# Attention and depthwise convolution on eight cores: VectorE's probability sums as tensor_reduce, sums in groups of 4 and 8, first half head by head

## The chip, the cores and the metric

The kernel runs on the 8 cores of one Trainium2 chip; each core computes two of the 16 images, and the cores exchange nothing. The metric is the device time of the slowest core in microseconds.

## The reference

All arrays are float32; the input has 16 images of 384 channels and 32x32 pixels.

```python
# layer 0
x = x + attention(group_norm(x), qkv_w, proj_w, proj_b)
# layer 1
x = x + depthwise_conv_11x11(group_norm(x), kernels(weight_coord, radius, weights))
...
def attention(x, ...):                 # 1024 tokens, 12 heads of 32
    q, k, v = split(x @ qkv_w.T)
    attn = softmax(q @ k.T * 32 ** -0.5)
    return (attn @ v) @ proj_w.T + proj_b
```

The group norm has 32 groups of 12 channels. The 11x11 kernels of layer 1 are sums of four tent functions, weighted for each channel.

## The kernel before

**Tiles and loops.** The 12 heads are taken in three groups of 4 (HG), so there are six groups over the two images (index a). A group's 1024 queries are taken in two halves of 512 (index x, 12 halves in all), a half's keys in 8 tiles of 128 (index u = 8x + t, 96 steps). TensorE computes, for each step and head, the scores of 128 keys against 512 queries (`scores`, line 864), ScalarE their exponential into `probs`, a ring of 4 steps (line 1056), and TensorE multiplies them with the values into `acc_o` (`pv`, line 876), four heads side by side in narrow column groups. So that the exponential is stable, each half first needs the maximum of every query's scores: `smax` (line 845) computes the scores the other way round, 32 tiles a half, and VectorE reduces each (`maximum`, line 1272); the result is negated, turned by TensorE (`max_rows`), copied by VectorE (`max_copy`) and written by a transfer into row 96 of the queries' buffer `qp`. From then on every score comes with its maximum subtracted. Queries and keys are held as a high and a low part, and `pack` copies them from `stage_q` and `stage_k` into `qp` and `kp`, six transfers a head.

**The sums.** The denominators are sums of the probabilities over the keys. GpSimd and VectorE add a half's 8 steps elementwise, two heads (128x1024 elements) in one instruction (`add_up`, line 666), and TensorE multiplies the total with ones into `acc_d` (`den`, line 888). `DEN_GROUPS` says over how many steps one total runs (8), `SUM_HOMES` where it lies: in `probsum`, or in the front of `y_first` while that is free (up to the fifth half), in turns. `by_pool` and `DVE_HELPS` say which adds are VectorE's: the second pair of heads in steps 2, 5 and 7 of a half of the first image, in steps 5 and 7 of the second's, and all adds of the last half. ScalarE may overwrite a ring place only when `pv` and the adds have read it (`wait_summed`).

**Around it.** `qk` and `values` are the projections of the input, three matmuls for each product of split parts; `proj` is the output projection. Layer 1 runs through `repeat` (ScalarE), `turn` (TensorE), `turn_out` (VectorE) and `conv` (TensorE, line 928) in 24 chunks an image. Six banks of PSUM go round between all kinds of tiles.

**The order.** Every engine's queue is fixed when the kernel is built. `plan` lists all jobs with a cost in us, a due time in steps and what they come after; `Work.order` plays this through and lets each free engine take, of the jobs that are ready, the one that is due first. The convolution of the first image is due from step 66 on, one chunk in each 1.7 steps (`CONV_FROM`, `CONV_PACE`). An engine executes its queue strictly in order and waits at semaphores. Weights come in four parts (`W_PARTS`); VectorE computes the low parts of the first two, GpSimd of the others. For the first group the copies of heads 0 and 2 are issued by SyncE, those of heads 1 and 3 by ScalarE, first the first half of the tokens of all heads, then the second. The maxima of a half are taken for all heads against the first 512 keys, then against the others.

Of the kernel before, what the change touches and what calls it, by code (L numbers as in the profile page):

```python
# [36 lines left out]
DEN_GROUPS = [(8,)] * HALVES  # L37
# [4 lines left out]
W_PARTS = ((0, P), (C, C + P), (P, C), (C + P, 3 * C))  # L42
# [54 lines left out]
DVE_HELPS = ((2, 5, 7), (5, 7))  # L97
# [48 lines left out]
def unit(k):  # L146
# [4 lines left out]
    return j, half * MT + tile, keys  # L151


def conv_us(r, k):
    (lo, end), (left, right) = reach_y(r), reach_x(k)
    return .03 + (end - lo) * (right - left) * 4 * COLUMN_US
# [6 lines left out]
TILE_US = QN * COLUMN_US  # L163

# [64 lines left out]
def plan():  # L229
# [5 lines left out]
    def sum_step(u, j):  # L235

        return ("add", u + (u in DEN_FIRST), j // ADD_HEADS)

# [9 lines left out]
    for i in range(len(W_PARTS)):  # L248
        us = (.52, .52, .83, 1.8)[i]
# [7 lines left out]
    put("DVE", ("tent",), 4., 6, [("consts_in",), ("max_copy", 0)])  # L257
# [6 lines left out]
    def qk_due(a, i):  # L264
        return {0: -60, 1: -20, 2: 2, 3: 23, 4: 38, 5: 54}[a] + i

    def qk_piece(a, i, ct):
# [5 lines left out]
        else:  # L273
            after += [("qk", a - 1, 3, CT - 1), ("w_rest", 2), ("w_rest", 3)]
        put("PE", ("qk", a, i, ct), 3 * tile, qk_due(a, i), after, opens=("qk", a, i) if ct == 0 else None)

    for a in range(ALL):
# [9 lines left out]
        for i in range(4):  # L287
            after = [("qk", a, i, CT - 1)]
            if i == 0 and a > 0:
                after += [("pack", a - 1, j, QC - 1) for j in range(HG)]  # L290
            put("ACT", ("qk_hi", a, i), .59, qk_due(a, i) - 1, after)
            put("DVE", ("qk_lo", a, i), .70, qk_due(a, i) - 1, [("qk_hi", a, i)], frees=("qk", a, i))
        for h in range(QC if a == 0 else 1):
            for j in range(HG):
                after = [("qk_lo", a, 1 + 2 * h if a == 0 else 3)]
                after += [("scores", STEPS * (a - 1) - 1, HG - 1)] if a >= 2 else []
                queue = "ACT" if a == 0 and j % 2 else "SP"
                put(queue, ("pack", a, j, h if a == 0 else QC - 1), 3.9, qk_due(a, 3) + .1 * j, after, lag=LAND)
    for b in range(BATCHES):
        for t in range(KT):  # L300
            after = [("xn_rest", b, at) for at in range(XN_PARTS)] + [("w_rest", 2), ("w_rest", 3)]
            due = -10 + t if b == 0 else 43 + t
# [5 lines left out]
    for x in range(HALVES):  # L308
        a, half = divmod(x, QC)
        for n in range(MAX_UNITS):  # L310
            k = half * MAX_UNITS + n
            due = KT * (x - 1) + (n + 1) / HG - MAX_LEAD if x > 0 else -50
            j, _, keys = unit(k)
# [1087 lines left out]
```

## Time and profile before

| | |
|---|---|
| median of 3 runs | 589.31 us (585.98 to 590.05) |
| the profiled execution | 589.34 us, span 587.1 us |
| spans of the cores | 573.8 to 587.1 us |
| TensorE (PE) busy | 532.2 us, 91% |
| VectorE (DVE) busy | 447.4 us, 76% |
| GpSimd (POOL) busy | 367.4 us, 63% |
| ScalarE (ACT) busy | 322.6 us, 55% |

The profile shows the slowest core, core 5. Matmuls are pipelined: one is recorded from its start to its modelled end, so neighbours overlap, and what one costs is the distance between starts. The granted clock is the share of TensorE's full speed that the chip allowed in a stretch. In rows in order of time, the first number is the start, the second the duration of the merged instructions, "x8" their number, and the bracket the idle time of the engine before them with what ended it; "<-issue" means nothing that the profile shows. In grouped rows, the part behind the first bar is the busy time and the mean duration in ns, the part behind the second the idle time ahead of the group.

### The profile page before, as it was taken

To read this page: it belongs to the slowest core of one execution; us is meant where nothing else is said; L and a number is where in the kernel's file an instruction comes from. 1 tells how busy PE (TensorE), PEld (TensorE's weight loads), DVE (VectorE), ACT (ScalarE), POOL (GpSimd) and SP (SyncE) were. 2 spreads that over 40 slices of the span, in tenths; PEclk is the share of its full clock that TensorE was granted. 3 is DMA by queue.
4 is the path that set the end of the run, shared out by engine and by line. 5 is a ranking of instruction groups with operands and counts; after the bars stand their busy time and mean duration, and the time that the engine had idled before them with its cause. 6 is when DMAs were issued, how large, how long until landed. Compare 5 with 4: busy or idle time off the path is not lost.

```text
span 587.1 us, 8372 instructions; the slowest of 8 cores (573.8 to 587.1 us)
## 1 busy us (share of the span) xinstructions
PE 532.2 (91%) x2710; PEld 338.3 (58%) x2710; DVE 447.4 (76%) x662; ACT 322.6 (55%) x538; POOL 367.4 (63%) x172
## 2 busy tenths in 40 slices
PE   0679999959998995999999999999899999997997
PEld 0556955424455452556765654446565665676997
DVE  3768888888868889777766876887979768984554
ACT  1602355847654752566466377956576688415860
POOL 4420068788859794889849938978898991410000
PEclk9988999969998996999999998999999999997999
DMA  8391540010810055100063030450000001000000
GB/s 222 108 224 50 120 96 2 3 53 18 182 37 1 21 125 145 73 2 19 1 138 97 3 109 19 101 133 17 19 34 6 20 18 38 2 18 19 37 37 36
DMA packets 20673, 35.26 MB, mean 60 GB/s; under 512 B 6488, under 2 KB 8984, under 8 KB 20632
## 3 DMA queue, kind: packets, MB, share of 16 engines
q1 hardware_dynamic: 19192, 32.99, 21.3%
q10 hardware_dynamic: 1440, 1.74, 1.4%
q8 instruction: 23, 0.38, 0.3%
q14 instruction: 18, 0.15, 0.1%
HBM read 12.42 MB, written 3.24 MB: 27 GB/s over the span
## 4 chain that ended last, share of the span: by engine, by line
PE 69%; issue 10%; DVE 8%; POOL 6%; ACT 3%; DMA 3%; SPq 1%; POOLq 0%; ACTq 0%; DVEq 0%
PE bank L845 14%; PE acc_o L876 12%; PE bank L864 12%; PE bank L928 10%; PE bank L832 7%; PE bank L817 4%; PE bank L913 4%; POOL probsum L666 4%; PE bank L947 3%; DVE probsum L666 3%; PE acc_d L888 2%; POOL y_first L666 2%; DVE halfmax L1272 2%; DMA y_first<-in_x 2%; DVE y_first L666 1%
## 5 line engine op out<-in xcount | busy, mean ns | idle before, releaser
L1272 DVE TENSOR_REDUCE halfmax<-bank 128x1 f32<-128x512 f32 x384 | 244.9, 682 | 68.3 <-PE bank L845 67.2
L1056 ACT ACTIVATE probs<-bank 128x512 f32<-128x512 f32 x384 | 210.3, 602 | 107.8 <-PE bank L864 103.1
L666 POOL TENSOR_TENSOR probsum<-probsum,probs 128x1024 f32<-128x1024 f32 x86 | 211.7, 2483 | 20.7 <-ACT probs L1056 14.9
L845 PE MATMUL bank<-kp,qp 96*128 96x512 f32 x384 | 161.0, 438 | 16.6 <-DVE halfmax L1272 10.4
L864 PE MATMUL bank<-qp,kp 97*128 97x512 f32 x384 | 154.6, 421 | 1.5 <-DVE y_second L1311 0.5
L845 PEld LDWEIGHTS bank<-kp,qp 96*128 96x128 f32 x384 | 73.8, 195 | 91.8 <-issue 76.3
L876 PE MATMUL acc_o<-probs,v 128*32 128x512 f32 x768 | 104.9, 619 | 0.1
L864 PEld LDWEIGHTS bank<-qp,kp 97*128 97x128 f32 x384 | 72.9, 193 | 44.2 <-ACT probs L1056 12.1
L666 POOL TENSOR_TENSOR probsum<-probs 128x1024 f32<-128x1024 f32 x18 | 42.5, 2380 | 63.9 <-ACT probs L1056 55.6
L928 PE MATMUL bank<-tent,stage_q 128*128 128x196 f32 (+5 forms) x384 | 76.3, 339 | 0.1
L928 PEld LDWEIGHTS bank<-tent,stage_q 128*128 128x128 f32 x384 | 65.9, 194 | 7.8 <-issue 2.5
L666 DVE TENSOR_TENSOR probsum<-probsum,probs 128x1024 f32<-128x1024 f32 x34 | 67.3, 1993 | 2.0 <-ACT probs L1056 1.5
L666 POOL TENSOR_TENSOR y_first<-y_first,probs 128x1024 f32<-128x1024 f32 x18 | 43.9, 2451 | 4.4 <-DVE y_first L666 3.0
L1325 DVE TENSOR_TENSOR stage_q<-bank,stage_k 128x512 f32<-128x512 f32 x48 | 32.7, 684 | 14.6 <-PE bank L913 14.3
L1133 POOL TENSOR_TENSOR attn<-attn,rden 128x512 f32<-128x512 f32 x12 | 16.3, 1356 | 41.3 <-DMA rden<-den_small 25.9
L832 PE MATMUL bank<-xn_hi,w_hi 128*128 128x512 f32 x72 | 31.0, 431 | 5.6 <-ACT xn_hi L978 4.1
L913 PE MATMUL bank<-consts_s,repeats 128*128 128x128 f32 x192 | 33.0, 297 | 3.2 <-ACT repeats L1024 3.0
L913 PEld LDWEIGHTS bank<-consts_s,repeats 128*128 128x128 f32 x192 | 29.5, 206 | 9.7 <-issue 4.6
L876 PEld LDWEIGHTS acc_o<-probs,v 128*32 128x32 f32 x768 | 15.3, 109 | 33.5 <-ACT probs L1056 17.8
L1024 ACT ACTIVATE repeats<-y_first,shift,rstd 128x512 f32<-128x512 f32 x24 | 31.8, 1326 | 4.7 <-PE bank L913 4.7
L1024 ACT ACTIVATE repeats<-y_second,shift,rstd 128x512 f32<-128x512 f32 x24 | 29.1, 1307 | 6.5 <-PE bank L913 6.2
L832 PE MATMUL bank<-xn_lo,w_hi 128*128 128x512 f32 x72 | 30.5, 424 | 0.0
(93 smaller groups left out, 480.1 us busy)
## 6 DMA issues: line engine op xcount, KB each, us to landing
qp<-stage_q SPq DMA_DIRECT2D x60, 128.0 KB, 2.4
kp<-stage_k SPq DMA_DIRECT2D x60, 128.0 KB, 2.4
y_first<-in_x SPq DMA_DIRECT2D x6, 512.0 KB, 6.7
rden<-den_small SPq DMA_DIRECT2D x11, 256.0 KB
attn<-in_x SPq DMA_DIRECT2D x4, 512.0 KB, 4.3
y_second<-in_x SPq DMA_DIRECT2D x3, 512.0 KB, 4.6
probs<-in_wqkv SPq DMA_DIRECT2D x1, 960.0 KB, 12.0
out_y<-y_first SPq DMA_DIRECT2D x3, 272.0 KB, 2.1
```

Source lines behind the costliest of these rows:

```text
L666: e.tensor_tensor(total, before, probs[:, u % PROB_RING, heads, :], ALU.add).then_inc(done, 1)
L817: mm = pe.matmul(ps[:, 0:C], xn[:, ct, t * P:(t + 1) * P], w[:, ct, 2 * C:3 * C], start=(ct == 0 and part == 0), stop=(ct == CT - 1 and pa ...
L832: mm = pe.matmul(ps[:], w[:, ct, col:col + P], xn[:, ct, q:q + QN], start=(ct == 0 and part == 0), stop=(ct == CT - 1 and part == 2))
L845: pe.matmul(ps[:], qp[0:3 * D, s, t // MT, j, t % MT * P:(t % MT + 1) * P], kp[0:3 * D, s, j, keys * QN:(keys + 1) * QN], start=True, stop ...
L864: pe.matmul(ps[:], kp[0:3 * D + 1, s, j, t * P:(t + 1) * P], qp[0:3 * D + 1, s, qc, j, :], start=True, stop=True).then_inc(st_full, 1)
L876: mm = pe.matmul(acc_o[D * j:D * j + D, :], v[:, t, h * D:(h + 1) * D], probs[:, u % PROB_RING, j, :], start=(t == 0), stop=(t == KT - 1), ...
L913: mm = pe.transpose(ps[:, k * P:(k + 1) * P], blocks[:, k], ident_s)
L928: mm = pe.matmul(rows[:, lo - top:end - top, left:right], z[:, (b * CHUNKS + c) % Z_RING, k], tent[:, lo - up:end - up, left - side:right ...
L1024: act.activation(repeats[:, n % REPEAT_RING].rearrange("c p y x k -> c p y k x"), pixels, ACT.Identity, bias=shift[1][:, 0:1], scale=rstd[ ...
L1056: act.activation(probs[:, u % PROB_RING, j, :], banks[BANK["scores", u, j]][:], ACT.Exp, scale=SCALE).then_inc(exp_done, 1)
L1272: dve.tensor_reduce(halfmax[:, half, col, keys:keys + 1], banks[BANK["smax", a, k]][:], AX.X, ALU.max).then_inc(smax_read, 1)
L1325: dve.tensor_tensor(z[:, n % Z_RING], banks[BANK["turn", b, c]][:].rearrange("q (k c) -> q k c", c=P), weights, ALU.mult).then_inc(z_ready, 1)
```

## The change

- VectorE's adds up to the last half are done by one `tensor_reduce` each, which reads two places of a buffer as a last axis of length 2: two places of the ring for the first add of a total, or the total and a place of the ring. For this the first home of the totals becomes a fifth place of `probs`.
- The halves are summed in turn over 4+4 and 8 steps, the last one over 4, 3 and 1; a step that is alone is multiplied with ones without an add. VectorE helps once a half (step 1).
- In the first half (`HEADS_FIRST`) the maxima are finished, turned and placed head by head, and the scores and exponentials of the first four steps run head by head (`nth`). The first packing goes in the order `FIRST_PACKED`, queries by SyncE and keys by ScalarE.
- The weights come in five parts, the values' first; GpSimd's low parts come after the last part of the normalised input.
- In the plan, costs (the narrow matmuls, `repeat`, `conv`), the due times of `qk` and `values` and the pace of the convolution (2.1) are others.

```diff
-DEN_GROUPS = [(8,)] * HALVES
+DEN_GROUPS = [(4, 4), (8,)] * (HALVES // 2 - 1) + [(4, 4), (4, 3, 1)]
-W_PARTS = ((0, P), (C, C + P), (P, C), (C + P, 3 * C))
+W_PARTS = ((0, P), (C, C + P), (2 * C, 3 * C), (P, C), (C + P, 2 * C))
...
+def alone(u):
+
+    return DEN_FIRST[DEN_IN[u]] == DEN_LAST[DEN_IN[u]]
...
-    same = [v for v in range(w) if SUM_HOMES[v] == SUM_HOMES[w]]
+    same = [v for v in range(w) if SUM_HOMES[v] == SUM_HOMES[w] and not alone(DEN_FIRST[v])]
...
-DVE_HELPS = ((2, 5, 7), (5, 7))
+DVE_HELPS = ((1,), (1,))
...
+HEADS_FIRST = 1
+
+FIRST_PACKED = ((0, 0), (1, 0), (0, 1), (1, 1), (2, 0), (2, 1), (3, 0), (3, 1))
+
+
+def unit(a, k):
 
     half, rest = divmod(k, MAX_UNITS)
-    keys, rest = divmod(rest, MAX_UNITS // QC)
-    j, tile = divmod(rest, MT)
+    n, tile = divmod(rest, MT)
+    j, keys = FIRST_PACKED[n] if a == 0 and half == 0 else divmod(n, QC)
     return j, half * MT + tile, keys
+
+
+def heads_done(x, n):
+
+    if x >= HEADS_FIRST:
+        return slice(0, HG) if n == MAX_UNITS - 1 else None
+    a, half = divmod(x, QC)
+    j = unit(a, half * MAX_UNITS + n)[0]
+    later = [unit(a, half * MAX_UNITS + m)[0] for m in range(n + 1, MAX_UNITS)]
+    return None if j in later else slice(j, j + 1)
+
+
+def placed(x, j):
+
+    return HG * x + j + 1 if x < HEADS_FIRST else (HG - 1) * HEADS_FIRST + x + 1
...
+def nth(u, j):
+
+    x, t = divmod(u, KT)
+    return KT * HG * x + PROB_RING * j + t if x < HEADS_FIRST and t < PROB_RING else HG * u + j
...
-    return .03 + (end - lo) * (right - left) * 4 * COLUMN_US
+    return .03 + (end - lo) * (right - left) * .0017
...
+NARROW_US = 1.06
...
-            put("POOL", ("w_rest", i), (2.7, 4.4)[i - W_FIRST], -60, [("split_weights", i), ("rstd", 0, 0)])
+            put("POOL", ("w_rest", i), (2.7, 1.8, 1.8)[i - W_FIRST], -60, [("split_weights", i), ("xn_rest", 0, XN_PARTS - 1)])
...
-        return {0: -60, 1: -20, 2: 2, 3: 23, 4: 38, 5: 54}[a] + i
+        return {0: -60, 1: -3, 2: 12, 3: 25, 4: 40, 5: 56}[a] + i
...
-            due = -10 + t if b == 0 else 43 + t
+            due = -2 + t if b == 0 else 43 + t
...
-            due = KT * (x - 1) + (n + 1) / HG - MAX_LEAD if x > 0 else -50
+            due = KT * (x - 1) + (n + 1) / HG - MAX_LEAD
...
-                put("POOL" if pool else "DVE", ("add", u, n), 2.42 if pool else 1.25, u + 1, after)
+                put("POOL" if pool else "DVE", ("add", u, n), 2.42 if pool else 1.25 if u >= DVE_ADDS_FROM else 2.25, u + 1, after)
...
-        put("PE", ("pv", u), HG * tile, u + 1.5, after)
+        put("PE", ("pv", u), NARROW_US, u + 1.5, after)
...
-            put("ACT", ("repeat", b, c), .68, at - 3, after)
+            put("ACT", ("repeat", b, c), 1.33, at - 3, after)
...
-CONV_FROM, CONV_PACE = 66, 1.7
+CONV_FROM, CONV_PACE = 66, 2.1
...
-        probs = sb("probs", [P, PROB_RING, HG, QN])
-        probsum = sb("probsum", [P, HG, QN])
+
+        probs = sb("probs", [P, PROB_RING + 1, HG, QN])
...
-        sums = [probsum[:],
+        sums = [probs[:, PROB_RING],
...
         def wait_summed(e, u, j):
 
+            if alone(u):
+                e.wait_ge(den_done, DEN_IN[u] + 1)
+                return
...
-                before = probs[:, (u - 1) % PROB_RING, heads, :]
             else:
                 wait_summed(e, u - 1, ADD_HEADS * n)
-                before = total
+            if n >= by_pool(u) and u < DVE_ADDS_FROM and (first or SUM_HOMES[w] == 0):
+
+                two = sorted((u % PROB_RING, (u - 1) % PROB_RING if first else PROB_RING))
+                pair = probs[:, two[0]:two[1] + 1:two[1] - two[0], heads, :]
+                e.tensor_reduce(total.rearrange("p j q -> p (j q)"), pair.rearrange("p r j q -> p (j q) r"),
+                                AX.X, ALU.add).then_inc(done, 1)
+                return
+            before = probs[:, (u - 1) % PROB_RING, heads, :] if first else total
             e.tensor_tensor(total, before, probs[:, u % PROB_RING, heads, :], ALU.add).then_inc(done, 1)
...
+        def pack_first(e, to, j, h):
+
+            e.wait_ge(lo_ready, 2 * h + 2)
+            tokens = slice(h * QN, (h + 1) * QN)
+            for name, at, part in PLACES:
+                if name == to:
+                    src = stages[to == "k"][D * j:D * j + D, part, tokens]
+                    blocks = slice(D * at, D * at + D)
+                    dst = qp[blocks, 0, h, j, :] if to == "q" else kp[blocks, 0, j, tokens]
+                    e.dma_start(dst.bitcast(F32), src.bitcast(F32)).then_inc(packed_first[h][j], 16)
...
-                if t == 0 and j == 0:
-                    pe.wait_ge(max_placed, 16 * (u // KT + 1))
+                if t == 0 and (j == 0 or u // KT < HEADS_FIRST):
+                    pe.wait_ge(max_placed, 16 * placed(u // KT, j))
...
-                for n in range(ADDS):
-                    wait_summed(pe, last, ADD_HEADS * n)
+                if alone(last):
+                    pe.wait_ge(exp_done, nth(last, HG - 1) + 1)
+                    summed = probs[:, last % PROB_RING]
+                else:
+                    for n in range(ADDS):
+                        wait_summed(pe, last, ADD_HEADS * n)
+                    summed = sums[SUM_HOMES[w]]
```

## Rows read from the trace of the kernel before

**Rows 1.** Span and mean granted TensorE clock of two cores.

```profile
core 0: 575.4 us, clock 0.973
...
core 5: 587.1 us, clock 0.965
```

**Rows 2.** Busy time by stretch, core 5: stretch, length, each engine, granted clock, DMA.

```profile
120.00:140.00 20.00, 12.66 (x52) 5.59 (x50) 16.62 (x18) 10.21 (x19) 18.07 (x11) 0.74 0.08 26
220.00:240.00 20.00, 13.21 (x53) 5.47 (x45) 16.31 (x14) 6.52 (x13) 11.95 (x6) 0.74 0.53 149
280.00:300.00 20.00, 20.00 (x107) 14.30 (x109) 15.42 (x23) 9.01 (x18) 15.12 (x8) 1.00 0.08 18
```

**Rows 3.** Grouped instructions: busy us, mean ns | idle before, and its releaser.

```profile
L1272 DVE TENSOR_REDUCE halfmax<-bank 128x1 f32<-128x512 f32 x384 | 244.9, 682 | 68.3 <-PE bank L845 67.2
L666 POOL TENSOR_TENSOR probsum<-probsum,probs 128x1024 f32<-128x1024 f32 x86 | 211.7, 2483 | 20.7 <-ACT probs L1056 14.9 <-DVE probsum L666 4.6
...
L666 DVE TENSOR_TENSOR probsum<-probsum,probs 128x1024 f32<-128x1024 f32 x34 | 67.3, 1993 | 2.0 <-ACT probs L1056 1.5 <-POOL probsum L666 0.5
...
L666 DVE TENSOR_TENSOR y_first<-y_first,probs 128x1024 f32<-128x1024 f32 x6 | 25.8, 4300 | 0.0
...
L888 PE MATMUL acc_d<-probsum,ones_s 128*32 128x512 f32 x80 | 10.6, 600 | 1.6 <-issue 1.6
```

**Rows 4.** In order of time from 118 us: start, us, engine, work, idle before.

```profile
118.83 8.17 DVE L666 TENSOR_TENSOR y_first<-y_first,probs 128x1024 f32<-128x1024 f32 x1
...
118.78 2.40 POOL L666 TENSOR_TENSOR y_first<-y_first,probs 128x1024 f32<-128x1024 f32 x1
...
127.75 0.77 PE L845 MATMUL bank<-kp,qp 96*128 96x512 f32 x1 [7.04 <-DVE halfmax L1272]
```

**Rows 5.** In order of time from 218 us.

```profile
218.16 9.38 DVE L666 TENSOR_TENSOR y_first<-y_first,probs 128x1024 f32<-128x1024 f32 x1
...
227.63 1.93 PE L888 MATMUL acc_d<-y_first,ones_s 128*32 128x512 f32 x8 [6.79 <-issue]
```

**Rows 6.** One VectorE add without GpSimd; a reciprocal beside GpSimd's adds.

```profile
240.00 0.24 DVE L1290 RECIPROCAL den_flat<-den_flat 128x16 f32<-128x16 f32 x1
...
234.42 7.76 POOL L666 TENSOR_TENSOR probsum<-probsum,probs 128x1024 f32<-128x1024 f32 x3 [7.97 <-ACT probs L1056]
...
487.78 2.36 DVE L666 TENSOR_TENSOR probsum<-probs 128x1024 f32<-128x1024 f32 x2 [1.29 <-PE acc_d L888]
```

**Rows 7.** TensorE from 265 us, in order of time.

```profile
264.99 0.40 PE L845 MATMUL bank<-kp,qp 96*128 96x512 f32 x1
265.23 0.40 PE L864 MATMUL bank<-qp,kp 97*128 97x512 f32 x1
265.56 1.06 PE L876 MATMUL acc_o<-probs,v 128*32 128x512 f32 x8
266.55 0.50 PE L845 MATMUL bank<-kp,qp 96*128 96x512 f32 x1
266.89 0.40 PE L864 MATMUL bank<-qp,kp 97*128 97x512 f32 x1
```

**Rows 8.** The start, in order of time.

```profile
17.33 1.80 POOL L1140 TENSOR_TENSOR w_lo<-probs,w_hi 128x768 fp32r<-128x768 f32 x1
...
17.39 1.75 DVE L1240 TENSOR_TENSOR shift<-gmean,rstd 128x1 f32<-128x1 f32 x1 [1.12 <-POOL rstd L1119]
...
36.78 0.96 PE L845 MATMUL bank<-kp,qp 96*128 96x512 f32 x3 [3.12 <-DMA kp<-stage_k]
...
42.97 5.45 PE L845 MATMUL bank<-kp,qp 96*128 96x512 f32 x9 [0.41 <-DVE halfmax L1272]
...
70.90 1.09 ACT L1056 ACTIVATE probs<-bank 128x512 f32<-128x512 f32 x2 [1.15 <-PE bank L864]
```

**Rows 9.** The tail, TensorE in order of time.

```profile
536.47 3.26 PE L913 MATMUL bank<-consts_s,repeats 128*128 128x128 f32 x12 [2.96 <-ACT repeats L1024]
```

**Rows 10.** Core 0, VectorE's adds into the second home: ns min/median/max.

```profile
L666 DVE TENSOR_TENSOR y_first<-y_first,probs x6: 1161/2593/4206, 116.8 to 215.6; 128x1024 f32<-128x1024 f32 x6
```

More of the change, by code:

```diff
@@ new lines, in plan @@
+            heads = heads_done(x, n)
+            after = [("smax", a, k)]
+            if heads and a > 0:
+                after.append(("max_rows", x - QC, HG - 1))
+            put("DVE", ("max", a, k), .69 + .25 * bool(heads), due, after, frees=("smax", a, k))
+            if heads is None:
+                continue
+            last = heads.stop - 1
+            due -= 2
+            put("PE", ("max_rows", x, last), .12, due, [("max", a, k)], opens=("max_rows", x, last))
+            after = [("max_rows", x, last)]
@@ new lines, in plan @@
+            if placed(x, last) > 1:
+                after.append(("max_dma", x, last - 1) if x < HEADS_FIRST and last > 0 else ("max_dma", x - 1, HG - 1))
+            put("DVE", ("max_copy", x, last), .3, due, after, frees=("max_rows", x, last))
+            put("SP", ("max_dma", x, last), .65, due, [("max_copy", x, last)], lag=LAND)
+    for u, j in TILES:
+        x, t = divmod(u, KT)
+        a = x // QC
+        due = nth(u, j) / HG
+        after = []
+        if t == 0:
+            after = [("max_dma", x, j)] if j in heads_of(x) else [("max_dma", x, HG - 1)] if j == 0 else []
+        put("PE", ("scores", u, j), tile, due, after + all_packed(a, j), opens=("scores", u, j))
+        after = [("scores", u, j)]
+        if u >= PROB_RING:
+            after += [("pv", u - PROB_RING), sum_step(u - PROB_RING, j)]
+        if u == 0:
+            after += [("w_rest", len(W_PARTS) - 1), ("proj_rest",)]
+        put("ACT", ("exp", u, j), .61, due, after, frees=("scores", u, j))
@@ L352, in plan @@
             after.append(("copy_acc", x - 1))
-        put("PE", ("pv", u), HG * tile, u + 1.5, after)
+        put("PE", ("pv", u), NARROW_US, u + 1.5, after)
     for w, last in enumerate(DEN_LAST):
-        after = [("add", last, n) for n in range(ADDS)]
+        after = [("exp", last, HG - 1)] if alone(last) else [("add", last, n) for n in range(ADDS)]
         if DEN_FIRST[w] % KT == 0 and w > 0:
             after.append(("copy_den", last // KT - 1))
-        put("PE", ("den", w), HG * tile, last + 1.5, after)
+        put("PE", ("den", w), NARROW_US, last + 1.5, after)
     for x in range(HALVES):
@@ L454, in plan @@
             if n == 0:
-                after += [("pack", ALL - 1, j, QC - 1) for j in range(HG)] + [("load_convw",)]
+                after += [("pack", ALL - 1, j) for j in range(HG)] + [("load_convw",)]
             put("DVE", ("turn_out", b, c), .7, at - 2, after, frees=("turn", b, c))
```

189 lines of the change are left out of this document (95 added, 94 removed).

## The prediction, made before the change was run

> **What bounds the kernel now.** I read the cores first: the slowest needs 587.1 us, core 0 does the same program in 575.4 us at nearly the same clock [rows 1]. So some 12 us are not work but waits that only some cores pay in full. Next the busy time by stretch: where nothing goes wrong, TensorE is busy 20.00 of 20 us at full clock; two stretches give 12.66 and 13.21 us, at a mean granted clock of 0.74 [rows 2]. TensorE is thus the bound nearly everywhere, and time is lost only where it is kept from work. Read in order of time, both holes have one cause. At 118.83 VectorE starts an add of two buffers in on-chip memory, and it takes 8.17 us; GpSimd had begun an add of its own at 118.78. At 218.16 another takes 9.38 us. TensorE stands 7.04 us behind the first, for the bank that VectorE's maximum should have emptied, and 6.79 us ahead of the sum that the second one completes [rows 4, 5]. The same add without GpSimd beside it takes half of 2.36 us, 1.18 [rows 6]. In the groups VectorE's adds have means of 4300 ns (6) and 1993 ns (34), so the long ones are only the worst of many [rows 3]. Core 0's longest of the 6 is 4206 ns [rows 10]: that is the difference between the cores.
>
> The Trainium skill, SBUF — State Buffer, "Who interferes with whom", says that a VectorE instruction with two SBUF inputs and a GpSimd instruction reading SBUF exclude each other for a whole instruction, and that tensor_reduce on trn2 never contends. By the first half, rows 4 agree; the second is shown by no long reduction here.
>
> **The change, part by part.** Counts come from the constants. Before: 7 x 2 adds in each of 12 halves, 168, of them 42 on VectorE (3 a half in six halves, 2 in five, 14 in the last). After: a half in two groups of 4 needs 3+3 tile adds, a half of 8 needs 7, the last (4, 3, 1) needs 3+2: 76 tile adds, 152 adds, of them 21 on VectorE (one in each of 11 halves, 10 in the last). GpSimd goes from 126 to 131 and VectorE's last half from 14 to 10.
>
> 1. VectorE's 28 adds before the last half become 11 reductions. One reads 2 x 1024 elements; the maximum reads 512 in 682 ns [rows 3], so four times that, less three starts of some 0.08 us (the maxima follow each other more closely than their length), gives 2.5 us as an upper and 2.2 us as a lower bound for the rate. If it is not held up, VectorE loses at least 28 x 1.18 = 33 us and probably (25.8 + 67.3 - 14 x 1.18 = 77 us) and gets back 11 x 2.3 = 25. Whether it is held up is the one open price. A reciprocal that reads and writes on-chip memory took 0.24 us in the middle of 7.76 us of GpSimd adds [rows 6]: one input, no wait. I take that row, as it is the nearest in kind; the other end is the 9.38 us of rows 5. What TensorE gets back: the two idle times, 7.04 + 6.79 = 13.8 us, plus the half clock behind them. A mean of 0.74 over 20 us is 10.4 us at half speed each, of which some 7 were idle, so between 0 and 10.4 us of it cost work. Together 13.8 to 24.2 us. But core 0, without the long waits, is only 11.7 us faster [rows 1], since GpSimd is late in that part of the kernel anyway (18.07 of 20 us busy [rows 2]). The other waits of 1 to 3 us go as well. Value: -17, ends -12 and -24.
>
> 2. Eight more sums on TensorE, 20 instead of 12. Each is four narrow matmuls like those of probabilities with values: an ordinary 512-column matmul starts 0.24 us after the one before (264.99, 265.23); from 265.23 to 266.89 lie two ordinary ones and one such group, which so costs 1.66 - 0.48 = 1.18 us [rows 7]. 8 x 1.18 = 9.4 us where TensorE is the bound, 0 where GpSimd is. One of the eight, in the third half, lies where GpSimd is busiest: +8, ends +5 and +10. The one tile that is summed alone saves its add.
>
> 3. GpSimd: 5 more adds of 2.42 us (211.7/86 is 2.46, held-up ones included [rows 3]) are 12 us. They fall unevenly: 11 a half where the groups are 4 and 4, 13 where it is 8, so 26.6 and 31.5 us, against a half of (536 - 71) / 12 = 39 us on average, from the first exponential to the tail [rows 8, 9]. They are hidden by TensorE, since GpSimd also starts earlier (point 4); without that cover they cost 12. Value 0, ends 0 and +12.
>
> 4. The start. GpSimd's split of the weights now waits for the last part of the normalised input, so it no longer overlaps the shift: VectorE took 1.75 us for one element a partition because GpSimd's 1.80 us ran beside it [rows 8]; a short instruction on 16 elements takes 0.24 [rows 6]. That is 1.5 us on the only chain there is. The packing is reordered so that head 0 of the first tokens has its six copies after three issues on each of two queues instead of six on one: the first maximum, which waited 3.12 us for a copy at 36.78, can start about 1.9 us sooner. On SyncE's queue the second half of head 0 now waits for its staging ahead of heads 2 and 3, which makes the last head about 2 us later; The first exponential came at 70.90 [rows 8]. Head 0 is through after 12 maxima of 0.6 us (head 1's first four lie between), at 34.9 + 7.2 = 42; a transpose, a copy and a transfer of some 3 us make 45. I say 48, since ScalarE issues 24 copies ahead of it, as before. But TensorE spent those 20 us on projections and values that now come later, so only its own holes count: between 37 and 51 us it follows VectorE (9 matmuls in 5.45 us at 42.97 [rows 8], where 2.1 would do). The three more transposes, copies and transfers are small and lie in those holes. Value -5, ends -10 and +2.
>
> 5. The tail. The second normalisation keeps TensorE idle 2.96 us, and half clock follows [rows 9], about 5 us together. Image 0's convolution is now paced at 2.1 instead of 1.7 units a chunk: due at 114 instead of 105 at its end, some three chunks of 2 us left for that gap. The last sum no longer waits for an add. Value -3, ends -5 and 0.
>
> 6. The planner's other costs and due times deal all queues anew. Nothing in the trace prices that: 0, ends -4 and +4 (half of one such hole either way).
>
> Sum: 587.1 - 17 + 8 + 0 - 5 - 3 = 570.1. The profiled execution took 589.34 us at a span of 587.1, 2.24 outside, and it is the median of the runs shown within 0.03. So 572.3, said 572.
>
> **The rivals.** (a) All holes close: -24 - 10 - 5 - 4 + 9.4 = -33.6, so 556; with point 4 at -5, 561. For it: dense stretches show that TensorE can run full. Against: GpSimd at 18 of 20 us. (b) GpSimd becomes the bound in the halves of 13 adds and gives back point 3's 12 us: 572 + 12 = 584. For it: 18.07 of 20 us busy [rows 2]. Against: it starts some 20 us earlier, and 31.5 us fit into 39. (c) Slower, by one mechanism: TensorE's order is fixed, so a sum that is not ready holds up everything queued behind it, scores above all, and now 20 sums do so instead of 12, twice in a half; in the second image all groups share one home, so GpSimd's next group also waits for that sum. It costs nothing while each is ready (1.6 us over ten sums [rows 3]), and 6.79 us plus slow clock when it isn't [rows 5]. Should eight to ten of them wait half of that, 3.4 us, it is +31: 572 + 31 = 603; from 17/8 = 2.1 us for each of the eight new ones the gain is gone, from 2.9 it is slower by 1%. Against it: that one long wait was for a held-up VectorE add. (d) The reduction is held up like the add, so the change doesn't do what it says: fewer waits, each longer by the 1.1 us that a reduction takes more, and point 1's 17 falls away: 589.
>
> The Trainium skill, VectorE: DVE Perf Modes, "Rules for kernel authors", calls tensor_reduce the slowest operation, always at 1x, and advises against it on a hot path. By that alone 11 x 1.1 us would be added to VectorE; it would be +12 us if VectorE were the bound, which rows 2 (15 to 17 of 20 us) do not show.
>
> **How the numbers follow.** The forecast (562 to 580) has 0.52, (a) 0.20, (b) 0.13, (c) 0.09, (d) 0.06. About 1% is what a measurement of this kernel can tell from no change: 583.4 to 595.2. Faster: 0.52 + 0.20 and a third of (b), 0.76. Same: the rest of (b) and (d), 0.15. Slower: 0.09. The range 558 to 586 leaves out (c), (d) and the end of (a), 0.2; its ends are also the sum with point 1 and 4 at their good ends (560) and with 3 at its bad one (584).
>
> **What would show it.** VectorE should have 11 reductions over probabilities of 2.2 to 2.5 us, none over 3, and no wait of TensorE over 4 us behind a maximum between 100 and 240 us; GpSimd's adds should fall to 2.4 us. TensorE should show 160 records of sums instead of 96, with idle time before them under 5 us in all. The first exponential should come before 52 us. The granted clock should be 0.9 or more in every stretch after 60 us, and the spans of the cores lie closer together. It would be wrong if reductions take 5 us (point 1), if TensorE waits at sums (c), if GpSimd is over 19 of 20 us busy with TensorE idle (b), or if the first scores wait as long as before (4).

## The result, and the profile after

The changed kernel takes 563.91 us (median of 4 runs, 563.01 to 565.5), the kernel before 589.68 us beside it (4 runs, 585.98 to 590.79). The ratio is 0.9576, with a 95% interval of 0.9527 to 0.9626: 25.8 us less, where 17 were forecast. The profiled execution took 563.17 us at a span of 561.3, so what is read in it stands for the median. A few executions ran up to 9% longer, with the cores of one die or both at a lower granted clock; the ratios leave them out.

The cores of the kernel after, span and mean granted TensorE clock. All eight lie within 5.7 us (555.6 to 561.3); before, they lay within 13.3 us (573.8 to 587.1).

```profile
core 0: 561.1 us, clock 0.987
core 1: 555.6 us, clock 0.993
core 2: 561.3 us, clock 0.994
```

The groups of the kernel after: busy us, mean ns of one | idle us before them, and who ended it.

```profile
L1365 DVE TENSOR_REDUCE halfmax<-bank 128x1 f32<-128x512 f32 x384 | 244.8, 682 | 78.0 <-PE bank L933 77.1
L746 POOL TENSOR_TENSOR probs<-probs 128x1024 f32<-128x1024 f32 x101 | 238.3, 2385 | 63.8 <-ACT probs L1149 51.5 <-PE acc_d L982 6.2 <-DVE probs L742 5.4
L1149 ACT ACTIVATE probs<-bank 128x512 f32<-128x512 f32 x384 | 208.6, 602 | 101.7 <-PE bank L953 96.2 <-PE acc_o L965 1.8 <-POOL y_first L746 1.5
...
L742 DVE TENSOR_REDUCE probs<-probs 128x1024 f32<-128x2048 f32 x9 | 21.1, 2346 | 3.3 <-PE acc_d L982 2.8 <-ACT probs L1149 0.6
...
L982 PE MATMUL acc_d<-probs,ones_s 128*32 128x512 f32 x128 | 17.0, 602 | 2.1 <-POOL probs L746 2.1
```

The reductions have a mean of 2346 ns, where the two-input adds of before had 4300 and 1993 [rows 3]. The sums on TensorE (128 records here and 32 of the second home) waited 2.1 us in all. GpSimd's adds fell from 2483 to 2385 ns.

Busy time by stretch of the kernel after, core 2: stretch, length, PE, PEld, DVE, ACT, POOL, granted clock, DMA share, GB/s.

```profile
40.00:60.00 20.00, 17.08 (x59) 12.25 (x58) 15.78 (x31) 3.11 (x6) 0.00 (x0) 0.83 0.25 59
...
120.00:140.00 20.00, 19.36 (x98) 10.86 (x91) 13.98 (x25) 13.59 (x27) 20.00 (x11) 1.00 0.22 49
...
220.00:240.00 20.00, 20.00 (x107) 11.74 (x106) 13.72 (x20) 10.69 (x21) 18.13 (x9) 1.00 0.01 4
...
340.00:360.00 20.00, 17.84 (x93) 8.11 (x92) 12.16 (x20) 16.45 (x26) 18.67 (x9) 1.00 0.49 111
```

The two stretches that had 12.66 and 13.21 us of TensorE at a clock of 0.74 [rows 2] now have 19.36 and 20.00 at full clock. GpSimd has no free time left in the first of them (20.00 of 20) and TensorE loses next to nothing all the same. What is still lost lies mainly in the first 60 us and around 350 us; later stretches have up to 1.8 us of TensorE idle each (18.18 us busy from 480 to 500). Of the signs that were named ahead, one failed: the first exponential came at 57.12 us and not before 52.

VectorE and then GpSimd of the kernel after, in order of time: start, us, engine, line, work, idle before.

```profile
140.20 2.34 DVE L742 TENSOR_REDUCE y_first<-probs 128x1024 f32<-128x2048 f32 x1
...
170.05 2.37 DVE L742 TENSOR_REDUCE y_first<-probs 128x1024 f32<-128x2048 f32 x1 [0.19 <-ACT probs L1149]
...
135.52 7.10 POOL L746 TENSOR_TENSOR probs<-probs 128x1024 f32<-128x1024 f32 x3
...
160.94 14.13 POOL L746 TENSOR_TENSOR probs<-probs 128x1024 f32<-128x1024 f32 x6
```

Both reductions lie wholly inside a run of GpSimd's adds (135.52 to 142.62, 160.94 to 175.07) and take what the others take. That is the step on which the change rests: beside such a run a two-input add took 8.17 us [rows 4].

### The profile page after: what moved, and what is told of

The parts are those of the page before. It is cut to its first block, busy times and chain, and to the rows that moved or that the text cites. A ratio compares the mean times of both kernels' runs of the same rounds, so it can differ in the third digit from the quotient of the medians.

```text
span 561.3 us, 8502 instructions; the slowest of 8 cores (555.6 to 561.3 us)
## 1 busy us (share of the span) xinstructions
PE 526.2 (94%) x2777; PEld 333.4 (59%) x2777; DVE 394.1 (70%) x647; ACT 320.3 (57%) x539; POOL 367.8 (66%) x178
## 4 chain that ended last, share of the span: by engine, by line
PE 84%; issue 3%; DMA 3%; DVE 3%; POOL 3%; ACTq 2%; ACT 1%; SPq 0%; POOLq 0%; DVEq 0%
PE bank L933 17%; PE bank L953 16%; PE acc_o L965 15%; PE bank L1022 11%; PE bank L920 8%; PE bank L1041 4%; PE bank L905 4%; PE bank L1007 4%; PE acc_d L982 3%; ACTq L808 2%; POOL probs L746 2%; DMA y_first<-in_x 2%; DMA den_flat<-rden 1%; DVE halfmax L1365 1%; ACT probs L1149 1%
## 5 line engine op out<-in xcount | busy, mean ns | idle before, releaser
L746 POOL TENSOR_TENSOR probs<-probs 128x1024 f32<-128x1024 f32 x101 | 238.3, 2385 | 63.8 <-ACT probs L1149 51.5
L933 PE MATMUL bank<-kp,qp 96*128 96x512 f32 x384 | 158.9, 430 | 6.5 <-DVE halfmax L1365 2.8
L953 PE MATMUL bank<-qp,kp 97*128 97x512 f32 x384 | 151.5, 416 | 2.7 <-ACT probs L1149 0.9
L933 PEld LDWEIGHTS bank<-kp,qp 96*128 96x128 f32 x384 | 72.1, 190 | 76.9 <-issue 59.2
L965 PE MATMUL acc_o<-probs,v 128*32 128x512 f32 x768 | 102.3, 605 | 0.0
L746 POOL TENSOR_TENSOR y_first<-y_first,probs 128x1024 f32<-128x1024 f32 x24 | 56.6, 2398 | 0.1
L1007 PE MATMUL bank<-consts_s,repeats 128*128 128x128 f32 x192 | 30.3, 282 | 0.0
L920 PE MATMUL bank<-xn_hi,w_lo 128*128 128x512 f32 x72 | 29.3, 407 | 0.0
L1125 ACT COPY v<-bank 128x384 f32<-128x384 f32 x16 | 7.7, 478 | 30.8 <-PE bank L905 17.6
```

Source lines behind the costliest of these rows:

```text
L746: e.tensor_tensor(total, before, probs[:, u % PROB_RING, heads, :], ALU.add).then_inc(done, 1)
L920: mm = pe.matmul(ps[:], w[:, ct, col:col + P], xn[:, ct, q:q + QN], start=(ct == 0 and part == 0), stop=(ct == CT - 1 and part == 2))
L933: pe.matmul(ps[:], qp[0:3 * D, s, t // MT, j, t % MT * P:(t % MT + 1) * P], kp[0:3 * D, s, j, keys * QN:(keys + 1) * QN], start=True, stop ...
L953: pe.matmul(ps[:], kp[0:3 * D + 1, s, j, t * P:(t + 1) * P], qp[0:3 * D + 1, s, qc, j, :], start=True, stop=True).then_inc(st_full, 1)
L965: mm = pe.matmul(acc_o[D * j:D * j + D, :], v[:, t, h * D:(h + 1) * D], probs[:, u % PROB_RING, j, :], start=(t == 0), stop=(t == KT - 1), ...
L1007: mm = pe.transpose(ps[:, k * P:(k + 1) * P], blocks[:, k], ident_s)
```

## The experiments

My theory after the result: the gain is the waits of VectorE's two-input adds, all of them and not the two long ones alone. Its rivals: the smaller groups, the order of the first half, or the planner's numbers brought part of it. All ratios are against the kernel before, run beside each on the same chip, with a 95% interval.

**Undo the reduction alone (e1).** Everything else of the change stays.

```diff
-            if n >= by_pool(u) and u < DVE_ADDS_FROM and (first or SUM_HOMES[w] == 0):
+            if False:
```

> The changed kernel with its 11 reductions replaced by the ordinary add of two buffers, in the same places of the same queues; nothing else differs. Theory L (what cost time before is that such an add and GpSimd's adds keep each other waiting): the 11 adds take between 1.2 and 10 us, mean above 3 us, TensorE gets new idle times behind maxima between 60 and 460 us, and the time rises from 564 to between 568 and 580 us. Rival P (the gain came from the new order, the plan's costs and the earlier start, and the reduction itself is worth nothing): an add is 1.1 us shorter than a reduction of 2.35 us, so the time stays at 564 within 2 us or falls by up to 2 us.

Measured: 590.9 us, ratio 1.0055 (1.0026 to 1.0085). The reduction is worth 27 us in the changed kernel, and all the rest with plain adds is 0.3 to 0.9% slower than the kernel before. VectorE, GpSimd and TensorE in order of time, core 0:

```profile
138.70 11.50 DVE L746 TENSOR_TENSOR y_first<-probs 128x1024 f32<-128x1024 f32 x1
...
135.00 7.07 POOL L746 TENSOR_TENSOR probs<-probs 128x1024 f32<-128x1024 f32 x3
142.02 2.36 POOL L746 TENSOR_TENSOR y_first<-probs 128x1024 f32<-128x1024 f32 x1
144.33 2.49 POOL L1247 TENSOR_TENSOR xn_lo<-attn,xn_hi 128x512 fp32r<-128x512 f32 x2
146.77 2.35 POOL L746 TENSOR_TENSOR y_first<-y_first,probs 128x1024 f32<-128x1024 f32 x1
150.34 2.35 POOL L746 TENSOR_TENSOR y_first<-y_first,probs 128x1024 f32<-128x1024 f32 x1 [1.23 <-DVE y_first L746]
...
150.94 1.36 PE L933 MATMUL bank<-kp,qp 96*128 96x512 f32 x2 [9.59 <-DVE halfmax L1365]
```

VectorE's add was issued at 138.70 and stayed out through six GpSimd instructions (the one under way counted) that follow one another without a gap. It got through in the 1.23 us in which GpSimd stood still, and GpSimd stood still there because its own next add needs this one. TensorE lost 9.59 us for the bank behind it. Three more took 8.37, 9.48 and 6.94 us; the other seven of the eleven took 1.16 to 1.40. So the waits of this kernel are 32 us in four adds (36.3 us less four times 1.18).

**The waits taken away in the kernel before (e5).** VectorE's 28 adds become reductions of the same size that read one buffer twice; nothing else moves. This leaves the running total out of those sums.

```diff
+            if n >= by_pool(u) and u < DVE_ADDS_FROM:
+                one = probs[:, u % PROB_RING, heads, :].rearrange("p j q -> p (j q)")
+                e.tensor_reduce(total.rearrange("p j q -> p (j q)"),
+                                one.unsqueeze(2).to_broadcast([P, ADD_HEADS * QN, 2]), AX.X, ALU.add).then_inc(done, 1)
+                return
```

> The kernel before, every queue in the same order, with VectorE's 28 adds before the last half replaced by a reduction of the same size whose two elements are the same ring element read twice; it leaves out what was summed before, so its denominators are not the reference's. It prices the waiting itself in the kernel before. Theory L: no reduction over 2.5 us, both long idle times of TensorE gone, time 589 to between 568 and 576 us. Rival C (only the 11.7 us by which the cores differ can come back, as core 0 has no wait over 4.2 us): 575 to 580 us. Rival G (GpSimd late anyway): above 583 us.

Measured: 568.42 us, ratio 0.9652 (0.9607 to 0.9697). Groups, VectorE:

```profile
L668 DVE TENSOR_REDUCE probsum<-probs 128x1024 f32<-128x2048 f32 x22 | 50.1, 2276 | 1.8 <-ACT probs L1061 1.7
...
L668 DVE TENSOR_REDUCE y_first<-probs 128x1024 f32<-128x2048 f32 x6 | 13.6, 2267 | 0.0
```

So the waits alone were worth 20 us in the order of before, although each of the 28 instructions is 1.1 us longer than a free add. What they do to the end depends on what surrounds them: 20 us there, 27 in the order of after. The cores tell which waits count. Core 0 of the kernel before, which had no add over 4.21 us, took 575.4 us and core 5 took 587.1 [rows 1, 10]; in e5 the same cores show:

```profile
core 0: 560.9 us, clock 0.993
...
core 5: 566.2 us, clock 0.979
```

That is 14.5 us less on the core that had short waits alone, and 20.9 us less on the one that had the two long ones as well (one execution of each kernel).

**The reduction in the kernel before (e2).** With the code of the change, VectorE takes the first add of every total (one a half; a reduction must read two places of one buffer), sums still over 8 tiles, GpSimd 143 adds instead of 126.

```diff
-DVE_HELPS = ((2, 5, 7), (5, 7))
+DVE_HELPS = ((1,), (1,))
...
-        probs = sb("probs", [P, PROB_RING, HG, QN])
-        probsum = sb("probsum", [P, HG, QN])
+        probs = sb("probs", [P, PROB_RING + 1, HG, QN])
```

> The kernel before with VectorE helping once in a half, in step 1, by a reduction, in place of 3 or 2 adds; sums over 8 steps, start and plan's costs as before. GpSimd has 143 adds instead of 126. Theory L: both holes of 7 us are gone, GpSimd's adds fall from 2.48 to 2.39 us, the time falls from 589 to between 572 and 580 us. Rival G (GpSimd was late in the first image's halves anyway, and 13 adds in every half make it the bound): TensorE waits for sums and scores instead, the time lands between 584 and 595 us. Rival P: no gain, 589 within 3 us or more.

Measured: 588.85 us, ratio 1.0012 (0.9977 to 1.0048): no gain. Groups of this kernel:

```profile
L672 POOL TENSOR_TENSOR probs<-probs 128x1024 f32<-128x1024 f32 x117 | 275.6, 2385 | 68.2 <-ACT probs L1062 44.5 <-PE acc_d L894 19.9 <-DVE probs L668 2.7
L1062 ACT ACTIVATE probs<-bank 128x512 f32<-128x512 f32 x384 | 210.5, 602 | 94.6 <-PE bank L870 58.8 <-POOL probs L672 17.9 <-POOL y_first L672 15.5
```

ScalarE's exponentials waited 17.9 + 15.5 = 33.4 us for GpSimd to leave a place of the ring, against 1.5 us in the kernel after, and GpSimd itself waited 19.9 us for TensorE's sums. That is the mechanism of rival (b): GpSimd's 17 more adds hold up the ring. But it is not the whole of it, as e9 below has the same 11 reductions and the same 143 adds on GpSimd in the changed kernel, and takes 570.83 us.

**Sums over 8 tiles in the changed kernel (e4, e9).** 14 sums instead of 20 and 143 adds on GpSimd instead of 131. e9 also builds the convolution's weights (the tent) earlier.

```diff
-DEN_GROUPS = [(4, 4), (8,)] * (HALVES // 2 - 1) + [(4, 4), (4, 3, 1)]
+DEN_GROUPS = [(8,)] * (HALVES - 1) + [(4, 3, 1)]
```

> The changed kernel with sums over 8 steps in all halves but the last (4, 3, 1 there): 14 sums instead of 20, 12 adds more for GpSimd (143). Theory T (a sum costs TensorE 1.18 us and GpSimd has room): 6 sums fewer are -7 us, so 557 to 560 us. Rival G (GpSimd is the bound where 13 adds fall in a half, and the groups of 4 are what relieves it): GpSimd over 19 of 20 us busy in several stretches, TensorE idle behind it, 564 to 576 us.

e4 gave 579.25 us, ratio 0.9837 (0.9793 to 0.9881), but not for the reason under test. VectorE, GpSimd and TensorE in order of time:

```profile
88.82 11.02 DVE L1274 TENSOR_TENSOR rden<-consts_s 128x18 f32<-128x18 f32 x1
99.88 0.18 DVE L1275 SCALAR_TENSOR_TENSOR rden<-rden 128x18 f32<-128x18 f32 x1
...
76.44 23.37 POOL L746 TENSOR_TENSOR probs<-probs 128x1024 f32<-128x1024 f32 x10 [5.41 <-DVE probs L742]
...
103.52 0.37 PE L942 MATMUL bank<-consts_s,negmax 128*16 128x128 f32 x1 [8.09 <-DVE negmax L1374]
```

An instruction on 18 elements a partition took 11.02 us, to the end of a run of ten GpSimd adds (99.81), and TensorE stood 8.09 us. So I moved the tent:

```diff
-    put("DVE", ("tent",), 4., 6, [("consts_in",), ("max_copy", 0, HG - 1)])
+    put("DVE", ("tent",), 4., -8, [("consts_in",), ("max_copy", 0, HG - 1)])
```

> The run eights (sums over 8 steps, 14 instead of 20) with the tent's due time -8 in place of 6, so that it is built ahead of GpSimd's first adds. Theory N (of the 15 us that eights lost, the 8.1 us hole at 103 us and its half clock were the tent waiting for GpSimd, one instruction of 18 elements 11.0 us): the hole is gone and the time falls from 579 to between 566 and 571 us; what is left over 564 is GpSimd's 12 more adds less TensorE's 6 fewer sums. Rival G (GpSimd is the bound and takes back whatever the hole gives): 574 to 579 us. If the groups of 4 are worth nothing: 557 to 563 us.

e9: 570.83 us, ratio 0.9726 (0.9678 to 0.9774). The place of the tent was worth 8.4 us of e4, and the groups of four are worth 6.9 us (7.6 and 8.0 against e10 and e6 below, which also have the tent early). By stretch, then ScalarE in order of time, core 2:

```profile
140.00:160.00 20.00, 16.80 (x54) 6.54 (x56) 9.99 (x18) 9.40 (x18) 17.94 (x9) 0.66 0.49 109
...
148.77 1.08 ACT L1149 ACTIVATE probs<-bank 128x512 f32<-128x512 f32 x2 [2.48 <-POOL y_first L746]
153.95 0.59 ACT L1171 COPY rden<-acc_d 128x512 f32<-128x512 f32 x1 [4.10 <-PE acc_d L982]
```

The next exponential waited 2.48 us for a place that GpSimd still read, then ScalarE 4.10 us for the sum, and this stretch had a clock of 0.66.

This kernel is 18 us faster than e2, with as many adds on GpSimd and as many reductions. ScalarE's exponentials wait for GpSimd almost as long (24.4 + 4.3 us against 33.4), so those waits aren't the difference. A part of it lies in the last half, which e2 still sums over 8 steps and e9 over 4, 3 and 1. Of the 40 us from 500 on, TensorE was busy 32.8 in e2 and 38.3 in e9. The first half of this stretch, e2 (core 7), then e9 (core 2):

```profile
500.00:520.00 20.00, 15.38 (x78) 10.08 (x78) 20.00 (x22) 5.07 (x10) 8.52 (x5) 0.97 0.00 1
...
500.00:520.00 20.00, 19.11 (x115) 16.30 (x108) 14.33 (x27) 2.62 (x6) 3.33 (x4) 1.00 0.04 13
```

The last half's groups, the due times of `qk` and `values`, the order of the first copies and the parts of the weights were not undone by themselves, so how the 18 us divide among them stays open.

**Each sum twice (e7).** The four matmuls of every sum are issued twice, so the denominators are doubled.

> The changed kernel with the four narrow matmuls of each of the 20 sums issued twice, so the denominators come out doubled and the output is not the reference's. Theory T (a sum costs TensorE 1.18 us, and TensorE is the bound nearly everywhere now): 20 x 1.18 = +24, less what falls in stretches where GpSimd sets the pace: 580 to 588 us. Rival G (GpSimd sets the pace in half of the halves): 568 to 578 us.

Measured: 581.45 us, ratio 0.9893 (0.9851 to 0.9936). 17.5 us for 20 sums: 0.88 us each, so 7 us for the eight new ones. From that, e9 gives an estimate of what twelve more GpSimd adds cost: six sums fewer give 5.3 us back, it is 6.9 slower, so the adds cost some 12 us of their 12 x 2.38 = 29.

**First half not head by head (e3, e6).**

```diff
-HEADS_FIRST = 1
+HEADS_FIRST = 0
```

> The changed kernel with HEADS_FIRST = 0: the first half's maxima are finished, turned and placed for all four heads at once, and its scores run step by step; the new packing order, weights' order and plan stay. Theory S (head by head brings the first exponentials forward, but TensorE only trades one kind of work for another there): first exponential 5 to 10 us later than 57.1 us, time up by 0 to 3 us, 564 to 567. Rival H (the earlier start is what gave GpSimd the lead that removed its lateness between 100 and 240 us): time up by 6 to 12 us, with TensorE idle between 100 and 240 us.

e3 gave 571.19 us, ratio 0.9705 (0.9666 to 0.9745). The time of the tent is tied to the last head's maximum, so it moved too. VectorE, GpSimd and TensorE:

```profile
85.94 2.60 DVE L1281 TENSOR_TENSOR tent<-rden 128x252 f32<-128x252 f32 x1
88.57 2.48 DVE L1283 SCALAR_TENSOR_TENSOR tent<-tent,rden,ones_s 128x252 f32<-128x252 f32 x1
91.09 2.44 DVE L1287 SCALAR_TENSOR_TENSOR tent<-tent,consts_s 128x252 f32<-128x252 f32 x1
93.56 2.44 DVE L1290 TENSOR_TENSOR tent<-tent,consts_s 128x252 f32<-128x252 f32 x1
...
88.22 7.50 POOL L746 TENSOR_TENSOR y_first<-y_first,probs 128x1024 f32<-128x1024 f32 x3
...
96.75 0.77 PE L933 MATMUL bank<-kp,qp 96*128 96x512 f32 x1 [6.36 <-DVE halfmax L1365]
```

In the kernel after, the same L1281 stood between GpSimd's adds and took 0.42 us. Here four instructions took 10 us, one GpSimd add's length each. e6 is e3 with the tent moved as in e9.

> The changed kernel with HEADS_FIRST = 0 as in the run heads_together, and the tent's due time -8 in place of 6, so that VectorE builds the tent before GpSimd has adds to do. Theory N (what heads_together lost was that the tent's instructions with two inputs ran beside GpSimd's adds, four of 2.5 us in place of 0.4, and not the later exponentials): the tent takes under 2.5 us, the time is 564 to 567 us. Rival H (the head start of 8 us for the exponentials is what counts): 569 to 572 us as in heads_together.

e6: 562.83 us, ratio 0.9578 (0.9542 to 0.9613), the changed kernel's ratio to within 0.0002. Its first exponential is at 67.69 us, that of the changed kernel at 57.12: head by head makes it 10.6 us earlier and is worth nothing at the end that can be told apart.

**The planner's old numbers (e8, e10).**

```diff
-    return .03 + (end - lo) * (right - left) * .0017
+    return .03 + (end - lo) * (right - left) * 4 * COLUMN_US
-NARROW_US = 1.06
+NARROW_US = .9626
-            put("ACT", ("repeat", b, c), 1.33, at - 3, after)
+            put("ACT", ("repeat", b, c), .68, at - 3, after)
-CONV_FROM, CONV_PACE = 66, 2.1
+CONV_FROM, CONV_PACE = 66, 1.7
```

> The changed kernel with the plan's numbers of before for conv, the narrow matmuls, repeat and the convolution's pace (1.7); due times of the projections and values as changed. Theory A (the slower pace leaves filler for the tail's gap of 3 us and half clock, the rest is neutral): TensorE idle again 2 to 3 us at the second normalisation of image 1, 566 to 570 us. Rival B (the truer costs keep the engines in step everywhere, and a good part of the gain is theirs): 572 to 582 us. Rival Z: no difference, within 2 us of 564.

e8: 576.02 us, ratio 0.9794 (0.9762 to 0.9826), again with the tent beside GpSimd's adds: five of its two-input instructions from 90.72 on took 2.28 to 2.44 us each, and TensorE stood 8.52 us at 104.56. e10 is e8 with the tent moved.

> The run old_costs (the plan's numbers and pace of before in the changed kernel) with the tent's due time -8. Theory N (8.5 of its 12 us were TensorE standing for a maximum behind the tent): 564 to 568 us, of which up to 4 us over 564 are the tail. Rival B (the costs themselves order the queues worse): 571 to 576 us.

e10: 563.23 us, ratio 0.9579 (0.9554 to 0.9605). TensorE in its tail:

```profile
511.05 0.72 PE L1007 MATMUL bank<-consts_s,repeats 128*128 128x128 f32 x4 [1.85 <-ACT repeats L1118]
512.12 0.72 PE L1007 MATMUL bank<-consts_s,repeats 128*128 128x128 f32 x4 [0.35 <-ACT repeats L1118]
513.20 0.92 PE L1007 MATMUL bank<-consts_s,repeats 128*128 128x128 f32 x4 [0.36 <-ACT repeats L1118]
```

The waits of the tail are there again, 2.56 us, and the total is the same: the new costs and the new pace together are worth nothing that can be told apart.

**Earlier values at the start (e11, e12).** In the first 60 us ScalarE copies the values of image 0 late. e11 has the changed kernel's order with the copies 58 us before their old due time and the tent moved; e12 is e6 with those copies early.

```diff
-            put("ACT", ("v_out", b, t), .48, due, after, frees=("v", b, t))
+            put("ACT", ("v_out", b, t), .48, -58 if b == 0 else due, after, frees=("v", b, t))
```

> The changed kernel with the tent's due time -8 and ScalarE's copies of image 0's values due at -58, so that one of them comes between the 24 issues of packing copies instead of behind 18 in a row, which hold a bank of values for 13.3 us while TensorE stands 1.9 us and runs at half clock. Theory V: TensorE loses 3 us less between 40 and 60 us: 560 to 563 us. Rival: the packing comes 0.5 us later and the order elsewhere falls differently: 563 to 567 us.

> The run together_tent_early (HEADS_FIRST = 0, tent's due time -8; 562.8 us) with ScalarE's copies of image 0's values due at -58. Theory V: 559 to 562 us. Rival: 562 to 566 us, as where all heads' maxima are finished at once TensorE has the second group's projections to do anyway.

e11: 569.12 us, ratio 0.9686 (0.966 to 0.9712), slower than the change. e12: 562.05 us, ratio 0.9566 (0.9538 to 0.9593), the lowest of all, but its interval covers the changed kernel's. VectorE of e11, and TensorE:

```profile
64.96 2.53 DVE L1283 SCALAR_TENSOR_TENSOR tent<-tent,rden,ones_s 128x252 f32<-128x252 f32 x1
67.53 2.47 DVE L1287 SCALAR_TENSOR_TENSOR tent<-tent,consts_s 128x252 f32<-128x252 f32 x1
...
71.10 0.79 PE L953 MATMUL bank<-qp,kp 97*128 97x512 f32 x1 [2.19 <-DVE stage_k L1398]
```

The tent met GpSimd's first adds (64.82 to 69.71) even at its early place. Its two long instructions took 4.1 us more than free ones, and e11 is 5.9 us slower than e10. From 60 to 80 us its TensorE was busy 16.95 us at a clock of 0.83 (19.17 us at full clock in e10), so most of the loss lies in that stretch; the share of the tent in it was not separated. No version here is shown to beat the change.

## Why the prediction was right in direction, and what was mis-sized

**Point 1, the reductions: right mechanism, wrong size.** Taken at -17, with ends at -12 and -24; measured 20 in the order of before (e5), inside the ends, and 27 in the order of after (e1), beyond the far one. The step that failed is "But core 0, without the long waits, is only 11.7 us faster": I used the difference between the cores as a brake on the price, as if core 0 had not waited. It had. The adds of before ahead of the last half, core 5 and then core 0 (the other group of core 5 is in rows 3):

```profile
L666 DVE TENSOR_TENSOR probsum<-probsum,probs 128x1024 f32<-128x1024 f32 x22 | 49.4, 2245 | 1.1 <-ACT probs L1056 0.5 <-POOL probsum L666 0.5
...
L666 DVE TENSOR_TENSOR probsum<-probsum,probs 128x1024 f32<-128x1024 f32 x22 | 53.4, 2429 | 1.3 <-ACT probs L1056 1.2
L666 DVE TENSOR_TENSOR y_first<-y_first,probs 128x1024 f32<-128x1024 f32 x6 | 16.0, 2672 | 0.0
```

Less 28 x 1.18 = 33 us, core 5 waited 49.4 + 25.8 - 33.0 = 42 us and core 0 waited 53.4 + 16.0 - 33.0 = 36 us. So the waits of the two cores differ by 6 us, and what core 0 took was no measure of a kernel without them: e5 makes core 0 itself 14.5 us faster. Of core 5's 42 us the two long adds are 15. I priced those two and left the other 27 to "The other waits of 1 to 3 us go as well" without a number. (The prediction's "77 us" takes off 14 adds of the last half, where the two groups hold 12 of them, at the free duration; the rows give 75.) The rate was right: 2.2 to 2.5 us were said, 2.27 to 2.37 are the means and the two shown. The rule of the Trainium skill cited with this point (SBUF — State Buffer, "Who interferes with whom"), that a reduction never contends on trn2, now has its rows, and the trace agrees: 140.20 and 170.05 above, and e5's 28, none over 2.29 us. Of its other half, the exclusion, rows 4 show that VectorE waited, but for longer than one instruction of GpSimd (8.17 us beside adds of 2.40).

**Points 2 to 6 together: said 0 (8 + 0 - 5 - 3 + 0), measured +3 without the reductions.** e1 has all of them and not point 1: 590.9 beside 587.75 us. Taken in this order, the miss of the total lies in point 1. Taken the other way it does not: e2 has the reductions in the order of before and gains nothing, and from there the rest of the change brings the whole gain. The sum treats the points as independent, and they are not: in the order of before, one add in each half for VectorE leaves GpSimd 17 more, and what the reductions give is lost again; the new groups leave it 5 more. The parts were not each right either.

**Point 2, eight more sums: right.** +8 said, 7.0 by e7; 0.88 us each instead of 1.18. The 1.18 came from a single gap of rows 7.

**Point 3, GpSimd: 0, right, with the cover named correctly.** Five more adds were hidden. Twelve more are not: e9 pays about 12 us for them. Rival (b) did not come, but its mechanism is real (e2, e9) and one change of the groups away. The row of 120 to 140 us shows how close: 20.00 of 20 us.

**Point 4, the start: half wrong.** The shift took 0.16 us instead of 1.75 [rows 8], and TensorE's first projection began at 18.88. But "The first exponential came at 70.90 ... I say 48" failed: it came at 57.12. In order of time, core 2 of the kernel after (SPq is SyncE's queue, and its rows are issues):

```profile
42.04 0.28 DVE L1383 CAST maxrow<-bank 4x128 fp32r<-4x128 f32 x1
...
32.57 12.45 SPq L808 DMA_DIRECT2D qp<-stage_q  x18
45.06 11.29 SPq L848 DMA_DIRECT2D qp<-maxrow  x3
...
56.67 0.40 PE L953 MATMUL bank<-qp,kp 97*128 97x512 f32 x1
...
57.12 0.60 ACT L1149 ACTIVATE probs<-bank 128x512 f32<-128x512 f32 x1
```

Up to the maxima the chain held: head 0 was said to be through at 42, and its row is copied at 42.04. Two steps then failed. I counted the copies on ScalarE's queue and forgot that 18 of them stand on SyncE's queue as well, ahead of the row's transfer, which leaves at 45.06, 2.7 us late; three more microseconds, as forecast for the way, make 48. The first scores start at 56.67, and TensorE has no wait longer than 0.4 us between 46.61 and then: nine microseconds are its fixed order, which sets values and projections ahead of them. I had asked when the data is there, and not when its turn comes. Even met in full, the term would have been worth nothing: e6 shows that an exponential 10.6 us later costs nothing, and its TensorE was busy 18.79 of the 20 us from 40 to 60 with other work. The -5 was reasoned from "only its own holes count". In the first 80 us TensorE is busy 57.67 us after and 56.44 before, so hardly any of them closed.

**Point 5, the tail: right in place, wrong in worth.** The 2.96 us wait before image 1's second normalisation [rows 9] is gone and comes back with the old numbers (1.85 + 0.35 + 0.36 us, e10), yet the total is the same. The kernel after has a wait of 1.82 us at 495.78 for `turn_out` that e10 doesn't have, so of the 2.96 us at most 1.1 are gained.

**Point 6, the deal of the queues: 0 with 4 either way, far too narrow.** In the change itself it was 0, by luck of place: the tent fell between GpSimd's adds. In e4, e3 and e8 the same few instructions met them, and moving them gave 8 us and more back (e4 to e9 8.4, e3 to e6 8.4, e8 to e10 12.8 us). A term for "anything small with two inputs lands beside a run of adds" belonged there, at -0 and +8 to +13.

**The rivals.** (a) "all holes close", 561, with a fifth of the chance, came nearest to 563.91: those between 100 and 240 us closed to within 0.7 us in each 20, those of the start did not, and from 340 to 360 us TensorE is busy 17.84 us. (c) fell: 2.1 us of waits over all sums. (d) fell by the reductions' 2346 ns. The rule of the Trainium skill (VectorE: DVE Perf Modes, "Rules for kernel authors") that calls a reduction the slowest operation and advises to consider restructuring on a hot path would, followed here, have made this kernel 27 us slower (e1): VectorE is 70% busy and pays 1.1 us more for each of 11, and gets back waits of up to 11.50.

## What to carry to other kernels

Sum the whole excess of a contended group (busy time less count times the free duration) before pricing its worst members, and don't use a core that also waits as the measure of none. Where a change moves work from one engine to another and reorders both, try its main part without the rest and the rest without it. Here reductions pay in either order (e5, e1), but handing adds to GpSimd gains nothing in the old order (e2), and the new order gains nothing without reductions (e1). Where VectorE and GpSimd both add in on-chip memory, give VectorE the forms with one input, even at twice the duration, and look for every small two-input instruction that a new schedule could set beside GpSimd's runs. When an experiment changes a schedule, look first for the side effect elsewhere: four of twelve here (e3, e4, e8, e11) measured, in whole or in part, the place of the tent and not their subject.

## What the runs showed of the hardware

- A blocked two-input VectorE instruction does not wait for one GpSimd instruction only. It stayed out through six in a row (11.50 us, e1) and for the rest of a run of ten (11.02 us for 18 elements, e4), and in both it was through only when GpSimd's run had ended (149.12 and 99.81). In e3 and e8 it got in after each single add (2.28 to 2.60 us). What decides between the two was not found. The Trainium skill, SBUF — State Buffer, "SBUF: two separate sides", says that the first to start holds the ports for a whole instruction and the other is fully blocked; e3 shows that length, and e1 and e4 a multiple of it.
- The size of the waiting instruction doesn't show in the wait: one of 18 elements a partition took 11.02 us, one of 1024 took 11.50. A reciprocal between them, with one input, took 0.16 us (e8, at 97.70).
- The granted clock also fell without one long idle time before it: in e9 TensorE had been busy 6.83 of the 10 us from 140 on, with no single idle time over 2.25 us, and from 150 to 160 us it was busy 9.98 of 10 us at a mean granted clock of 0.61, most of it at the lower of its two levels, 1.2 GHz.
- What stays open: the losses of the first 60 us (2.24 us busy of the first 20, 17.08 at a clock of 0.83 from 40 to 60), which no run here reduced by an amount that can be told apart, what else slowed e11 beside the tent, and which of the parts that were not undone by themselves makes the 18 us between e2 and e9.
